# Where the softmax probabilities of an attention step are scaled: from GpSimd to VectorE, directly behind the reciprocal

## The chip, the cores and the metric

The kernel runs on all 8 cores of one Trainium2 chip. Each core does the same program on its own 4 of the 32 batches, with no exchange between cores. The metric is the device time of the slowest core in microseconds (us).

## What is computed

A two-layer decoder on `x` (32 batches of 64 rows, 512 wide) with a context of the same shape. Layer 0 is a linear attention and a mixture of low-rank experts; layer 1 is a grouped attention (32 query heads, 8 key/value heads of 128) and a quantised product. The part in question is the softmax of layer 1, over 128 keys (64 of the context and 64 of the latents):

```python
q, k = rms_norm(q, q_norm_w), rms_norm(k, k_norm_w)
scores = jnp.einsum('bhgqd,bhkd->bhgqk', qg, k) * scale
probs = jax.nn.softmax(scores.astype(jnp.float32), axis=-1)
out = jnp.einsum('bhgqk,bhkd->bhgqd', probs, v)
...
return out @ Wo
```

## The kernel before

Layer 1 runs as 16 attention steps (`AT_STEP`): 8 key/value groups times 2 pairs of batches. All weights and activations that meet in a product are split in a high and a low part, and each product is three matmuls (`three_products`). ScalarE makes the high part of the weights (`kq_high`, `wo_high`), GpSimd the low part of the key and query weights (`kq_low`, L1034, 128x768 a piece, four pieces a group) and VectorE that of the output weights (`wo_low`, L1246).

Every engine has its own list of steps (`PE_ORDER`, `ACT_ORDER`, `DVE_ORDER`, `POOL_ORDER`), issued by `in_order` exactly as written; an engine that waits in one step lets nothing behind it pass. Semaphores tie the lists together.

One attention step i goes through these parts:

- TensorE: `keys_values` (L576; waits until the keys of the step before are scaled), `queries` (L592; waits until the queries of the step before are scaled), `transpose_keys`, `transpose_queries` (L615; waits for the scaled queries), `scores` (L636), later `transpose_probs` (L648), `attend` and `output_project` (both through L1379 to L1381).
- ScalarE: `evacuate` squares and sums the keys, `square_queries` squares the queries, `exp_scores` (L942) makes four exponentials with their sums.
- VectorE: `sum_queries` (L1271), `scale_keys` (L1265), `scale_queries` (L1278), `max_scores` (L1286), `reciprocal_probs` (L1293: the reciprocals of the four sums, 128x4), `probs_low` (L1298), `attended_low` (L1306), `add_output` (L1313).
- GpSimd: `key_root` and `query_root` (two small instructions each, L1040 and L1041), `normalise_probs` (L1059: the 128x512 exponentials times the reciprocals) and `kq_low`.

`normalise_probs` waits for the reciprocals of its step and until the probabilities of the step before are transposed (`pt_done`), since there is one buffer `pn`. `reciprocal_probs` in turn waits until the step before is normalised (`p_normed`). The loads of the next weights are issued on SP's queue when `kq_low` and `wo_low` have freed the raw buffers.

Of the kernel before, what the change touches and what calls it, by code (L numbers as in the profile page):

```python
# [10 lines left out]
ALU = mybir.AluOpType  # L11
# [121 lines left out]
    normalise_probs:2 key_root:4 query_root:4 kq_low:3.1 key_root:5 kq_low:3.2 kq_low:3.3 query_root:5  # L133
    normalise_probs:3 kq_low:4.0 key_root:6 query_root:6 key_root:7 kq_low:4.1 normalise_probs:4 kq_low:4.2
    kq_low:4.3 query_root:7 key_root:8 normalise_probs:5 kq_low:5.0 kq_low:5.1 kq_low:5.2 query_root:8 key_root:9
    normalise_probs:6 kq_low:5.3 query_root:9 key_root:10 normalise_probs:7 kq_low:6.0 kq_low:6.1 query_root:10
    key_root:11 normalise_probs:8 kq_low:6.2 kq_low:6.3 query_root:11 normalise_probs:9 key_root:12 query_root:12
    normalise_probs:10 key_root:13 kq_low:7.0 normalise_probs:11 kq_low:7.1 query_root:13 key_root:14 kq_low:7.2
    kq_low:7.3 key_root:15 query_root:14 normalise_probs:12 normalise_probs:13 query_root:15 normalise_probs:14
    normalise_probs:15 f1_low:0 f1_low:1 f1_low:2 f1_low:3 u_root:0 u_root:1  # L140
"""
# [17 lines left out]
    values_low:5 reciprocal_probs:3 probs_low:2 sum_queries:5 scale_keys:5 add_output:1 scale_queries:5 wo_low:2.0
    attended_low:2 wo_low:2.1 values_low:6 wo_low:2.2 scale_keys:6 sum_queries:6 wo_low:2.3 max_scores:4  # L160
    values_low:7 probs_low:3 reciprocal_probs:4 scale_queries:6 scale_keys:7 add_output:2 attended_low:3
    sum_queries:7 max_scores:5 values_low:8 reciprocal_probs:5 scale_queries:7 probs_low:4 scale_keys:8
    attended_low:4 max_scores:6 probs_low:5 add_output:3 sum_queries:8 wo_low:3.0 wo_low:3.1 reciprocal_probs:6
# [1 line left out]
    sum_queries:9 reciprocal_probs:7 scale_queries:9 values_low:10 probs_low:6 scale_keys:10 max_scores:8
    sum_queries:10 add_output:5 wo_low:4.0 scale_queries:10 values_low:11 reciprocal_probs:8 wo_low:4.1 probs_low:7
    scale_keys:11 attended_low:6 max_scores:9 sum_queries:11 reciprocal_probs:9 scale_queries:11 values_low:12
    wo_low:4.2 add_output:6 wo_low:4.3 max_scores:10 attended_low:7 sum_queries:12 probs_low:8 scale_keys:12
    add_output:7 scale_queries:12 reciprocal_probs:10 attended_low:8 max_scores:11 values_low:13 probs_low:9
    wo_low:5.0 reciprocal_probs:11 scale_keys:13 sum_queries:13 add_output:8 attended_low:9 wo_low:5.1 wo_low:5.2  # L170
    values_low:14 max_scores:12 probs_low:10 scale_keys:14 add_output:9 scale_queries:13 probs_low:11 wo_low:5.3
    wo_low:6.0 attended_low:10 reciprocal_probs:12 sum_queries:14 values_low:15 scale_queries:14 wo_low:6.1
    add_output:10 max_scores:13 attended_low:11 wo_low:6.2 reciprocal_probs:13 wo_low:6.3 probs_low:12
    sum_queries:15 scale_keys:15 add_output:11 scale_queries:15 attended_low:12 max_scores:14 probs_low:13
    wo_low:7.0 wo_low:7.1 reciprocal_probs:14 add_output:12 attended_low:13 max_scores:15 wo_low:7.2 wo_low:7.3
    probs_low:14 reciprocal_probs:15 add_output:13 attended_low:14 f1_weight:0 f1_weight:1 f1_weight:2 f1_weight:3
    probs_low:15 add_output:14 attended_low:15 u_low:0 add_output:15 u_stats:0 u_stats:1 u_low:1 shift:0 shift:1
    last_residual:0 last_residual:1
"""
# [1407 lines left out]
```

## Time and profile before

| | |
|---|---|
| median of 3 runs | 295.75 us (279.75 to 296.12) |
| the profiled execution, time | 278.12 us |
| the same, span from first to last instruction, slowest core | 275.9 us |
| TensorE busy | 256.1 us, 93% |
| VectorE busy | 182.9 us, 66%, 333 instructions |
| ScalarE busy | 187.7 us, 68% |
| GpSimd busy | 153.2 us, 56%, 180 instructions |
| chain that ended last, TensorE's share | 83% |

The times of the profile count from the first instruction of the slowest core. The busy shares are means over stages with different limits; the timeline and the table by stretches show where each engine has room. PE is TensorE, DVE VectorE, ACT ScalarE, POOL GpSimd.

### The profile page before, as it was taken

The page shows a single profiled execution, that of the slowest core. Times are in us where ns is not written, and L with a number is a line of the kernel's source. Part 1 is how long each engine was busy: PE and PEld are TensorE (multiplying, and loading weights), DVE is VectorE, ACT ScalarE, POOL GpSimd, SP SyncE. Part 2 cuts the span into 40 slices and gives each one's busy share as a digit, 9 for nine tenths or more (in the row PEclk, how much of TensorE's full clock was granted, in tenths as well). Part 3 has the DMA queues.
Part 4 walks back from the last instruction along what each step waited for, and adds up shares of the span by engine and source line. Part 5 has one row for each costly group of instructions (what it writes and reads, how often), then busy time and mean ns, then how long its engine had stood idle before and what let it go on. Part 6 is the DMA issues. An engine that isn't in the chain of part 4 may idle for free.

```text
span 275.9 us, 5107 instructions; the slowest of 8 cores (274.4 to 275.9 us)
## 1 busy us (share of the span) xinstructions
PE 256.1 (93%) x1716; PEld 211.1 (77%) x1716; DVE 182.9 (66%) x333; ACT 187.7 (68%) x503; POOL 153.2 (56%) x180
## 2 busy tenths in 40 slices
PE   5699999999986996988999999999999999999795
PEld 5366766599845875877888898888988898888573
DVE  0699999879247446456767754854865586776854
ACT  2276999998654578389788679758755958566500
POOL 1106541665808059688899588847863773423631
PEclk9999999999999998999999999999999999999999
DMA  4999600000000830563455433281207222482002
GB/s 130 274 295 327 234 2 1 2 0 2 2 0 2 245 138 0 151 229 118 138 151 208 151 117 114 71 245 68 80 1 207 101 76 76 102 280 77 5 0 76
DMA packets 9530, 31.03 MB, mean 112 GB/s; under 512 B 1568, under 2 KB 1824, under 8 KB 9504
## 3 DMA queue, kind: packets, MB, share of 16 engines
q1 hardware_dynamic: 9216, 30.17, 35.0%
q10 hardware_dynamic: 288, 0.52, 0.8%
q8 instruction: 14, 0.23, 0.3%
q14 instruction: 12, 0.10, 0.1%
HBM read 30.17 MB, written 0.52 MB: 111 GB/s over the span
## 4 chain that ended last, share of the span: by engine, by line
PE 83%; DVE 4%; POOL 4%; ACT 3%; DMA 3%; issue 2%; SPq 0%; ACTq 0%; POOLq 0%
PE op L1379 5%; PE op L1380 5%; PE op L1381 5%; PE tqp L1379 5%; PE tqp L1381 5%; PE tqp L1380 5%; PE kp L636 5%; PE kp L407 3%; PE qp L1379 3%; PE gmp L442 3%; PE qp L1381 3%; PE qp L1380 3%; PE op L476 3%; PE gmp L1379 3%; PE op L566 3%; PE qp L396 3%
## 5 line engine op out<-in xcount | busy, mean ns | idle before, releaser
L1034 POOL TENSOR_TENSOR l_wkq<-raw_kq,l_wkq 128x768 fp32r<-128x768 f32 x32 | 59.2, 1866 | 15.6 <-ACT l_wkq L887 15.6
L887 ACT ACTIVATE l_wkq<-raw_kq 128x768 fp32r<-128x768 f32 x32 | 26.2, 845 | 2.3 <-DMA raw_kq<-in_l_w 2.0
L1059 POOL TENSOR_TENSOR p_norm<-p_exp,prec 128x512 f32<-128x512 f32 x16 | 17.8, 1113 | 17.6 <-DVE prec L1293 16.5
L1379 PE MATMUL op<-l_wkq,latent_t 128*128 128x512 f32 x64 | 26.5, 414 | 0.9 <-issue 0.9
L1379 PE MATMUL tqp<-l_wo,oT 128*128 128x512 f32 x64 | 25.9, 405 | 1.1 <-issue 0.9
L1380 PE MATMUL op<-l_wkq,latent_t 128*128 128x512 f32 x64 | 25.4, 397 | 0.0
L1381 PE MATMUL op<-l_wkq,latent_t 128*128 128x512 f32 x64 | 25.2, 394 | 0.0
L1381 PE MATMUL tqp<-l_wo,oT 128*128 128x512 f32 x64 | 25.2, 393 | 0.0
L1380 PE MATMUL tqp<-l_wo,oT 128*128 128x512 f32 x64 | 25.1, 392 | 0.0
L1000 POOL TENSOR_TENSOR qn<-qn,qrec 128x1024 f32<-128x1024 f32 x8 | 16.8, 2106 | 13.2 <-DVE qrec L1140 13.2
L942 ACT ACTIVATE p_exp<-kp,bias 128x128 f32<-128x128 f32 x64 | 22.7, 375 | 0.2
L1271 DVE TENSOR_REDUCE q_ss<-q_sq 128x4 f32<-128x512 f32 x16 | 10.9, 684 | 15.0 <-ACT q_sq L915 14.9
L1379 PE MATMUL gmp<-l_wkq,latent_t 128*128 128x256 f32 x64 | 19.2, 301 | 0.5 <-DVE ks L1265 0.4
L1381 PE MATMUL gmp<-l_wkq,latent_t 128*128 128x256 f32 x64 | 18.4, 288 | 0.0
L1380 PE MATMUL gmp<-l_wkq,latent_t 128*128 128x256 f32 x64 | 18.4, 288 | 0.0
L915 ACT ACTIVATE q_sq<-op 128x512 f32<-128x512 f32 x16 | 9.6, 601 | 12.1 <-PE op L1381 12.1
L1041 POOL TENSOR_TENSOR q_r<-q_ms,consts 128x4 f32<-128x4 f32 x16 | 17.0, 1065 | 1.3
L957 ACT ACTIVATE oT<-qp 128x512 fp32r<-128x512 f32 x16 | 9.6, 598 | 10.9 <-PE qp L1381 9.2
L770 ACT ACTIVATE kexp<-kp,knmax 128x512 f32<-128x512 f32 x16 | 10.9, 696 | 8.0 <-DVE knmax L1121 8.0
L1306 DVE TENSOR_TENSOR oT<-qp,oT 128x512 fp32r<-128x512 f32 x16 | 11.0, 688 | 7.6 <-ACT oT L957 7.5
L1313 DVE TENSOR_TENSOR xres<-tqp,xres 128x512 f32<-128x512 f32 x16 | 11.0, 686 | 6.1 <-PE tqp L1381 6.0
L1379 PEld LDWEIGHTS tqp<-l_wo,oT 128*128 128x128 f32 x64 | 12.0, 188 | 3.9 <-issue 1.2
(257 smaller groups left out, 793.9 us busy)
## 6 DMA issues: line engine op xcount, KB each, us to landing
raw_kq<-in_l_w SPq DMA_DIRECT2D x16, 768.0 KB, 6.8
raw_kv<-in_l_w SPq DMA_DIRECT2D x8, 512.0 KB, 12.9
obuf<-in_l_w SPq DMA_DIRECT2D x8, 512.0 KB, 4.1
raw_wo<-in_l_w SPq DMA_DIRECT2D x8, 512.0 KB, 4.8
raw_kq<-in_f_wq SPq DMA_DIRECT2D x3, 256.0 KB, 5.9
raw_kq<-in_f_sc SPq DMA_DIRECT2D x3, 256.0 KB, 7.7
xres<-in_x SPq DMA_DIRECT2D x2, 256.0 KB, 6.2
cn<-in_ctx SPq DMA_DIRECT2D x2, 256.0 KB, 7.7
```

The source lines that it names most:

```text
L636: mm = nc.tensor.matmul(sp_[:, at:at + P], qT[:, b, half * P:(half + 1) * P], keys(i, b), start=True, stop=True)
L887: nc.scalar.activation(kq(group, 0, q * KQ_PIECE, KQ_PIECE), raw_piece(raw_kq, q, KQ_PIECE), ACT.Copy).then_inc(S["kq_high"], 1)
L942: last = nc.scalar.activation(pe_[:, a, :], sp_[:, a * P:(a + 1) * P], ACT.Exp, bias=bias[:, a:a + 1], accum_out=psum_[:, a:a + 1])
L1000: nc.gpsimd.tensor_tensor(heads(qn[:, :, j, :]), heads(qn[:, :, j, :]), spread(qrec[:, p, :, j, :], L0_DH), ALU.mult).then_inc(S["q_norm"], 1)
L1034: nc.gpsimd.tensor_tensor(kq(group, 1, q * KQ_PIECE, KQ_PIECE), raw_piece(raw_kq, q, KQ_PIECE), plain(kq(group, 0, q * KQ_PIECE, KQ_PIECE) ...
L1041: return nc.gpsimd.tensor_tensor(root[:], mean[:], consts[:, 0:n], ALU.pow)
L1059: nc.gpsimd.tensor_tensor(pn[:], pe_[:], spread(prec[:], P), ALU.mult).then_inc(S["p_normed"], 1)
L1306: nc.vector.tensor_tensor(by_batch(oT[:, 1, :, :]), by_head(op), plain(by_batch(oT[:, 0, :, :])), ALU.subtract).then_inc(S["o_split"], 1)
L1313: nc.vector.tensor_tensor(at, yp, at, ALU.add).then_inc(S["y_added"], 1)
L1379: nc.tensor.matmul(out, stationary[0], moving[0], start=first, stop=False)
L1380: nc.tensor.matmul(out, stationary[0], moving[1], start=False, stop=False)
L1381: return nc.tensor.matmul(out, stationary[1], moving[0], start=False, stop=last)
```

## The change

The step `normalise_probs` is taken out of GpSimd's list and put into VectorE's, each of its 16 instances directly behind `reciprocal_probs` of the same number. The operation, its operands and its waits are the same. GpSimd's other steps keep their order, and so do VectorE's. The rest of the program is unchanged.

```diff
 POOL_ORDER
-    key_root:0 kq_low:1.1 kq_low:1.2 key_root:1 kq_low:1.3 query_root:1 key_root:2 kq_low:2.0 normalise_probs:0
-    query_root:2 kq_low:2.1 kq_low:2.2 normalise_probs:1 query_root:3 key_root:3 kq_low:2.3 kq_low:3.0
+    key_root:0 kq_low:1.1 kq_low:1.2 key_root:1 kq_low:1.3 query_root:1 key_root:2 kq_low:2.0 query_root:2
+    kq_low:2.1 kq_low:2.2 query_root:3 key_root:3 kq_low:2.3 kq_low:3.0 key_root:4 query_root:4 kq_low:3.1
...
 DVE_ORDER
-    wo_low:0.1 scale_queries:1 wo_low:0.2 wo_low:0.3 values_low:2 reciprocal_probs:0 scale_keys:2 sum_queries:2
-    scale_queries:2 max_scores:1 probs_low:0 reciprocal_probs:1 sum_queries:3 values_low:3 attended_low:0
+    wo_low:0.1 scale_queries:1 wo_low:0.2 wo_low:0.3 values_low:2 reciprocal_probs:0 normalise_probs:0 scale_keys:2
+    sum_queries:2 scale_queries:2 max_scores:1 probs_low:0 reciprocal_probs:1 normalise_probs:1 sum_queries:3
...
 GpSimd's steps
-            def normalise_probs(i):
-
-                pool.wait_ge(S["prec_ready"], i + 1)
-                at_least(pool, S["pt_done"], i)
-                nc.gpsimd.tensor_tensor(pn[:], pe_[:], spread(prec[:], P), ALU.mult).then_inc(S["p_normed"], 1)
...
 VectorE's steps
+            def normalise_probs(i):
+
+                dve.wait_ge(S["prec_ready"], i + 1)
+                at_least(dve, S["pt_done"], i)
+                nc.vector.tensor_tensor(pn[:], pe_[:], spread(prec[:], P), ALU.mult).then_inc(S["p_normed"], 1)
```

The places in the lists on which the prediction rests, before the change: VectorE has `values_low:2 reciprocal_probs:0 scale_keys:2`, `reciprocal_probs:4 scale_queries:6 scale_keys:7`, `values_low:8 reciprocal_probs:5 scale_queries:7 probs_low:4` and `reciprocal_probs:8 wo_low:4.1 probs_low:7 scale_keys:11`; GpSimd has `key_root:7 kq_low:4.1 normalise_probs:4 kq_low:4.2`, `key_root:8 normalise_probs:5 kq_low:5.0` and `key_root:11 normalise_probs:8 kq_low:6.2 kq_low:6.3` (in the first two with the steps of other numbers between them left out).

## Rows read from the trace of the kernel before

**Rows 1.** The page's first line: the span of the profiled execution.

```profile
span 275.9 us, 5107 instructions; the slowest of 8 cores (274.4 to 275.9 us)
```

**Rows 2.** Ten-us stretches: PE, PEld, DVE, ACT, POOL busy; PE clock, DMA share, GB/s.

```profile
105.00:115.00 10.00, 8.70 (x45) 7.32 (x46) 4.42 (x12) 6.50 (x15) 8.22 (x8) 0.83 0.23 79
...
135.00:145.00 10.00, 10.00 (x58) 8.62 (x57) 6.48 (x14) 7.38 (x21) 8.81 (x10) 1.00 0.63 194
...
245.00:255.00 10.00, 9.91 (x62) 8.61 (x61) 7.97 (x14) 7.30 (x26) 2.08 (x2) 1.00 0.43 141
```

**Rows 3.** Groups by line: count, busy us and mean ns, idle before and its releaser.

```profile
L1059 POOL TENSOR_TENSOR p_norm<-p_exp,prec 128x512 f32<-128x512 f32 x16 | 17.8, 1113 | 17.6 <-DVE prec L1293 16.5 <-PE qp L648 1.1
...
L1174 DVE TENSOR_TENSOR xres<-xres,obuf 128x512 f32<-128x512 f32 x2 | 1.4, 692 | 0.1
```

**Rows 4.** Timeline, step 0: start us, duration us, engine, line, instruction, idle before.

```profile
120.80 0.18 DVE L1293 RECIPROCAL prec<-psums 128x4 f32<-128x4 f32 x1 [1.49 <-ACT p_exp L942]
121.01 0.35 DVE L1265 TENSOR_SCALAR ks<-gmp,k_r 128x128 f32<-128x128 f32 x1
...
121.51 0.35 PE L1379 MATMUL gmp<-l_wkq,latent_t 128*128 128x256 f32 x1 [0.36 <-DVE ks L1265]
```

**Rows 5.** Timeline, step 1.

```profile
127.55 0.18 DVE L1293 RECIPROCAL prec<-psums 128x4 f32<-128x4 f32 x1 [1.54 <-ACT p_exp L942]
...
128.04 0.69 DVE L1271 TENSOR_REDUCE q_ss<-q_sq 128x4 f32<-128x512 f32 x1 [0.31 <-ACT q_sq L915]
...
130.13 0.69 DVE L1278 TENSOR_TENSOR qs<-op,q_r 128x512 f32<-128x512 f32 x1 [0.18 <-POOL q_r L1041]
...
130.88 0.66 PE L622 MATMUL kp<-ident,qs 128*128 128x128 f32 x4
```

**Rows 6.** Timeline, two places where VectorE's wo_low meets a GpSimd instruction.

```profile
115.86 1.02 POOL L1041 TENSOR_TENSOR q_r<-q_ms,consts 128x4 f32<-128x4 f32 x1
...
116.02 0.68 DVE L1246 TENSOR_TENSOR l_wo<-obuf,l_wo 128x512 fp32r<-128x512 f32 x1
...
148.85 1.85 POOL L1034 TENSOR_TENSOR l_wkq<-raw_kq,l_wkq 128x768 fp32r<-128x768 f32 x1
...
149.41 1.83 DVE L1246 TENSOR_TENSOR l_wo<-obuf,l_wo 128x512 fp32r<-128x512 f32 x1
```

**Rows 7.** Timeline, step 4.

```profile
157.61 1.86 POOL L1034 TENSOR_TENSOR l_wkq<-raw_kq,l_wkq 128x768 fp32r<-128x768 f32 x1
...
158.76 0.18 DVE L1293 RECIPROCAL prec<-psums 128x4 f32<-128x4 f32 x1 [0.22 <-ACT p_exp L942]
...
158.85 0.67 DVE L1278 TENSOR_TENSOR qs<-op,q_r 128x512 f32<-128x512 f32 x1
...
159.76 0.39 PE L1379 MATMUL op<-l_wkq,latent_t 128*128 128x512 f32 x1
```

**Rows 8.** Timeline, step 8.

```profile
195.35 0.55 POOL L1041 TENSOR_TENSOR k_r<-k_ms,consts 128x1 f32<-128x1 f32 x1
...
195.96 0.84 ACT L887 ACTIVATE l_wkq<-raw_kq 128x768 fp32r<-128x768 f32 x1
...
196.10 0.18 DVE L1293 RECIPROCAL prec<-psums 128x4 f32<-128x4 f32 x1
...
197.49 0.34 DVE L1265 TENSOR_SCALAR ks<-gmp,k_r 128x128 f32<-128x128 f32 x1
...
198.51 0.37 PE L1379 MATMUL gmp<-l_wkq,latent_t 128*128 128x256 f32 x1
```

**Rows 9.** Timeline, VectorE behind the last reciprocal of the kernel.

```profile
254.10 0.69 DVE L1313 TENSOR_TENSOR xres<-tqp,xres 128x512 f32<-128x512 f32 x1 [0.65 <-PE tqp L1381]
```

**Rows 10.** Timeline, step 5.

```profile
167.22 1.58 ACT L887 ACTIVATE l_wkq<-raw_kq 128x768 fp32r<-128x768 f32 x2
...
167.85 0.18 DVE L1293 RECIPROCAL prec<-psums 128x4 f32<-128x4 f32 x1
...
170.23 0.36 PE L1379 MATMUL qp<-pT,v_first 128*128 128x256 f32 x1
```

More of the change, by code:

```diff
@@ L130 @@
     context_root:4 context_root:5 y_root:1 kq_low:1.0 z_root:1 context_root:6 context_root:7 query_root:0
-    key_root:0 kq_low:1.1 kq_low:1.2 key_root:1 kq_low:1.3 query_root:1 key_root:2 kq_low:2.0 normalise_probs:0
-    query_root:2 kq_low:2.1 kq_low:2.2 normalise_probs:1 query_root:3 key_root:3 kq_low:2.3 kq_low:3.0
[L133 to L140, printed above, removed]
+    key_root:0 kq_low:1.1 kq_low:1.2 key_root:1 kq_low:1.3 query_root:1 key_root:2 kq_low:2.0 query_root:2
+    kq_low:2.1 kq_low:2.2 query_root:3 key_root:3 kq_low:2.3 kq_low:3.0 key_root:4 query_root:4 kq_low:3.1
+    key_root:5 kq_low:3.2 kq_low:3.3 query_root:5 kq_low:4.0 key_root:6 query_root:6 key_root:7 kq_low:4.1
+    kq_low:4.2 kq_low:4.3 query_root:7 key_root:8 kq_low:5.0 kq_low:5.1 kq_low:5.2 query_root:8 key_root:9
+    kq_low:5.3 query_root:9 key_root:10 kq_low:6.0 kq_low:6.1 query_root:10 key_root:11 kq_low:6.2 kq_low:6.3
+    query_root:11 key_root:12 query_root:12 key_root:13 kq_low:7.0 kq_low:7.1 query_root:13 key_root:14 kq_low:7.2
+    kq_low:7.3 key_root:15 query_root:14 query_root:15 f1_low:0 f1_low:1 f1_low:2 f1_low:3 u_root:0 u_root:1
 """
@@ L159 @@
[L159 to L163, printed above, removed]
@@ L164 @@
-    wo_low:3.2 wo_low:3.3 scale_queries:8 values_low:9 max_scores:7 attended_low:5 scale_keys:9 add_output:4
[L165 to L178, printed above, removed]
+    wo_low:0.1 scale_queries:1 wo_low:0.2 wo_low:0.3 values_low:2 reciprocal_probs:0 normalise_probs:0 scale_keys:2
@@ new lines @@
+    sum_queries:2 scale_queries:2 max_scores:1 probs_low:0 reciprocal_probs:1 normalise_probs:1 sum_queries:3
+    values_low:3 attended_low:0 scale_queries:3 scale_keys:3 probs_low:1 max_scores:2 wo_low:1.0 reciprocal_probs:2
+    normalise_probs:2 wo_low:1.1 values_low:4 sum_queries:4 scale_keys:4 wo_low:1.2 wo_low:1.3 attended_low:1
+    scale_queries:4 max_scores:3 add_output:0 values_low:5 reciprocal_probs:3 normalise_probs:3 probs_low:2
+    sum_queries:5 scale_keys:5 add_output:1 scale_queries:5 wo_low:2.0 attended_low:2 wo_low:2.1 values_low:6
@@ new lines @@
+    wo_low:2.2 scale_keys:6 sum_queries:6 wo_low:2.3 max_scores:4 values_low:7 probs_low:3 reciprocal_probs:4
+    normalise_probs:4 scale_queries:6 scale_keys:7 add_output:2 attended_low:3 sum_queries:7 max_scores:5
+    values_low:8 reciprocal_probs:5 normalise_probs:5 scale_queries:7 probs_low:4 scale_keys:8 attended_low:4
+    max_scores:6 probs_low:5 add_output:3 sum_queries:8 wo_low:3.0 wo_low:3.1 reciprocal_probs:6 normalise_probs:6
+    wo_low:3.2 wo_low:3.3 scale_queries:8 values_low:9 max_scores:7 attended_low:5 scale_keys:9 add_output:4
@@ new lines @@
+    sum_queries:9 reciprocal_probs:7 normalise_probs:7 scale_queries:9 values_low:10 probs_low:6 scale_keys:10
+    max_scores:8 sum_queries:10 add_output:5 wo_low:4.0 scale_queries:10 values_low:11 reciprocal_probs:8
+    normalise_probs:8 wo_low:4.1 probs_low:7 scale_keys:11 attended_low:6 max_scores:9 sum_queries:11
+    reciprocal_probs:9 normalise_probs:9 scale_queries:11 values_low:12 wo_low:4.2 add_output:6 wo_low:4.3
+    max_scores:10 attended_low:7 sum_queries:12 probs_low:8 scale_keys:12 add_output:7 scale_queries:12
@@ new lines @@
+    reciprocal_probs:10 normalise_probs:10 attended_low:8 max_scores:11 values_low:13 probs_low:9 wo_low:5.0
+    reciprocal_probs:11 normalise_probs:11 scale_keys:13 sum_queries:13 add_output:8 attended_low:9 wo_low:5.1
+    wo_low:5.2 values_low:14 max_scores:12 probs_low:10 scale_keys:14 add_output:9 scale_queries:13 probs_low:11
+    wo_low:5.3 wo_low:6.0 attended_low:10 reciprocal_probs:12 normalise_probs:12 sum_queries:14 values_low:15
+    scale_queries:14 wo_low:6.1 add_output:10 max_scores:13 attended_low:11 wo_low:6.2 reciprocal_probs:13
@@ new lines @@
+    normalise_probs:13 wo_low:6.3 probs_low:12 sum_queries:15 scale_keys:15 add_output:11 scale_queries:15
+    attended_low:12 max_scores:14 probs_low:13 wo_low:7.0 wo_low:7.1 reciprocal_probs:14 normalise_probs:14
+    add_output:12 attended_low:13 max_scores:15 wo_low:7.2 wo_low:7.3 probs_low:14 reciprocal_probs:15
+    normalise_probs:15 add_output:13 attended_low:14 f1_weight:0 f1_weight:1 f1_weight:2 f1_weight:3 probs_low:15
+    add_output:14 attended_low:15 u_low:0 add_output:15 u_stats:0 u_stats:1 u_low:1 shift:0 shift:1 last_residual:0
@@ L179 @@
+    last_residual:1
 """
```

6 lines of the change are left out of this document (2 added, 4 removed).

## The prediction

> **What bounds the kernel now.** I read the page first, then the table by stretches, then the groups by line of VectorE and GpSimd, and last the timeline around each of the 16 reciprocals. The span is 275.9 us [rows 1]; the profiled execution took 278.12, so 2.2 lie around it. Of the three runs shown one is at 279.75, near it, and the median, 295.75, is 6% above it. My sum is made against 278.12 and holds for runs of that level.
>
> The table by stretches says where a gain or a loss can arise at all. From 135 to 255 us, twelve stretches, TensorE is busy for 10.00 of 10 us, in the last for 9.91 [rows 2]. There it is the bound: what another engine does is worth nothing so long as its result comes before TensorE asks for it, and everything that comes later is added to the end one for one. So the question is not whether VectorE has time (it is busy for 6.5 and 8.0 us of the first and last of these stretches [rows 2]) but whether each thing that it hands to TensorE has as much slack as it is delayed. Only up to 131 us and at the end does TensorE wait often enough that something could be gained.
>
> **The change part by part.** GpSimd loses 16 instructions of 1.113 us, 17.8 us in all, ahead of which it sat idle for 17.6 us, nearly all for the reciprocal [rows 3]. Nothing of this is on TensorE's path inside the full stretches, so I count it as no gain.
>
> VectorE gains 16 instructions. The nearest row with the same shape and two inputs in SBUF, the residual's addition, takes 0.692 us [rows 3]; 16 make 11 us of work. Each waits for its own reciprocal, so it takes the place in time of the instruction that now follows and moves everything behind it by about 0.7 us, until VectorE reaches a wait that it had anyway. No DMA is moved. Behind it in line are whatever steps the list has, and I went through all 16:
>
> Step 0. The scaling of keys starts at 121.01, 0.21 behind the reciprocal, and TensorE waits for just that: it starts at 121.51 after 0.36 of waiting for it [rows 4]. No slack: +0.7.
>
> Step 1. The sum of the squared queries starts at 128.04 because it waits 0.31 for ScalarE. With the multiplication from 127.76 to 128.45 in front it starts 0.4 later. GpSimd's root, the scaling at 130.13 (ends 130.82) and the transposition at 130.88 hang on it with 0.06 us of slack [rows 5]: +0.4. That the transposition of the probabilities can start earlier in this step returns nothing, as what comes behind it still waits for these queries.
>
> Now VectorE and GpSimd get in each other's way. At 149.41 a `wo_low`, which has two inputs in SBUF, starts while a `kq_low` runs on GpSimd (148.85 to 150.70), and it takes 1.83 us, that is until 0.54 behind the other's end [rows 6]. Beside a small root instruction it takes 0.68, as if alone [rows 6]. So a multiplication that meets a running `kq_low` waits for its end and is done 0.54 later.
>
> The Trainium skill, page SBUF — State Buffer, section SBUF: two separate sides, has this as a rule: an instruction of VectorE with two SBUF inputs and a GpSimd instruction that reads SBUF share a port pair, and whichever starts first keeps it for its whole duration. The row with `kq_low` agrees; the row with the small root doesn't, since there VectorE's 0.68 us lie wholly inside the other's 1.02. By the rule in full, roots would hold up the multiplication too, in step 6 above all, and by my reading of that step the sum below would be 0.2 larger; I go by the rows.
>
> Step 4. `kq_low` runs from 157.61 to 159.47. The reciprocal is ready at 158.94, the multiplication therefore ends at about 160.0, and the scaling of queries, which now starts at 158.85 and ends at 159.52, ends at 160.7. `queries:7` starts on TensorE at 159.76 and needs it [rows 7]: +1.0. Without the collision it would be +0.5: 0.7 of delay on 0.24 of slack (159.52 against 159.76).
>
> Step 8. GpSimd's small root ends at 195.90. The next in its list is now `kq_low:6.2`, which no longer has the multiplication in front of it, so it starts before the reciprocal (196.10) is there and runs to about 197.8; the multiplication ends at 198.35. Behind it GpSimd has `kq_low:6.3` waiting (its high part is ready at 196.80), and VectorE has `wo_low:4.1`, again with two inputs in SBUF [rows 8]. Which of the two gets in first no row shows. If VectorE, the chain `wo_low`, `probs_low`, `scale_keys`, which now takes from 196.19 to 197.83, starts at 198.4 and ends at 200.0; `keys_values:12`, now at 198.51, starts then: +1.5. If GpSimd, which has asked for longer, the chain waits for another 1.86 us and ends at 201.7: +3.2. I take GpSimd, since it stands in line first, and keep both for the range. Without any collision the delay of 0.7 is just what `scale_keys` has as slack (197.83 against 198.51), and the step costs nothing.
>
> Of the other steps I charge nothing. In steps 2, 3 and 11 the multiplication collides too (in 11 it also waits for a transposition), but VectorE waits soon behind for ScalarE or TensorE and what it hands on is in time; step 3 is the tightest. In 7, 9, 10, 12, 13 and 14 GpSimd is idle or nearly so, and the delay of 0.7 ends in such a wait. In step 15 it falls into the 0.65 us for which VectorE waits ahead of the addition at 254.10 [rows 9]. The end of the kernel is not touched.
>
> Sum: 0.7 + 0.4 + 1.0 + 3.2 = 5.3 us. 278.12 + 5.3 = 283.4, which is 1.9% above. A measurement of this kernel can tell about 2%, 5.6 us, from no change: the limit is 283.7.
>
> **The rivals.**
>
> Covered. The collisions don't come, because the multiplication, reading its second input from four numbers a row, doesn't wait for GpSimd as `wo_low` does, or because the steps have moved against each other. Then steps 0 and 1 cost 1.1, step 4 0.5 or, where the delay is taken up, nothing, and step 8 nothing: 279.2 to 279.7. For it: no row shows this operation on VectorE. Against it: the only rows of VectorE with two SBUF inputs beside a `kq_low` show the wait.
>
> Slower: `kq_low:5.0` overtakes in step 5. ScalarE's first piece (of the two from 167.22, 1.58 together; one alone takes 0.84 [rows 8]) is ready at about 168.06; the reciprocal ends at 168.03 [rows 10]. Without the multiplication in its list GpSimd takes `kq_low:5.0` as soon as that piece is there. If it gets the port first, the multiplication ends at 168.1 + 1.86 + 0.54 = 170.5, the scaling of queries and `probs_low` behind it take 1.25, and `attend:4`, now at 170.23, starts at about 171.8: +1.6, in all 6.9, 285.0, over the limit. It decides from the point where GpSimd starts before 168.07, where VectorE would. By the rows VectorE is ahead by a few hundredths, so I leave it out of the sum.
>
> Slower: the clock. From 105 to 115 the granted clock is 0.83 of full speed [rows 2], a mix of the two levels, 2.4 GHz and 1.2 GHz for a third of the time, 3.4 us; ahead of that TensorE had several waits in a row. If the wait of 3.2 us in step 8 does the same, the 3.4 us at half speed add 1.7: 285.1, and with step 5 as well 286.7. Against it: this is one single wait behind some 60 us of unbroken work at full clock [rows 2].
>
> Faster by over 2%. Earlier roots and `kq_low` pieces bring weights and queries forward. Against it: from 135 to 255 TensorE has no idle time to win back, and what it waits for in front is set by VectorE, which has more to do.
>
> **How the numbers follow.** The collisions of steps 4 and 8 have 0.55: 283.4 with GpSimd first, 281.7 with VectorE first. Of this 0.18 lies over the limit, since the terms are read to some tenths and the limit is 0.3 away. Covered has 0.22, step 5 0.14, the clock 0.06, faster 0.03. Slower by over 2%: 0.18 + 0.14 + 0.06 = 0.38; within 2%: 0.37 + 0.22 = 0.59; faster 0.03. The range goes from covered, 279.0, to step 5 and clock together, 287.0.
>
> **What would show it.** In the groups by line the multiplication stands on VectorE with a mean clearly over 0.692 us if it waits for GpSimd, with some near 2; at 0.69 the rival covered holds. In TensorE's waits, one of about 3 us (or 1.5) for the scaled keys ahead of `keys_values:12` and one of 1 us for the scaled queries ahead of `queries:7`, and 16 times the transposition of the probabilities without a wait. The stretches between 135 and 255 should lose busy share in those two places alone. I am wrong if TensorE waits in other steps, if VectorE gets in between the two pieces in step 8, or if the loss in the first two steps is taken up by ScalarE's own lag. A wait of TensorE for `transpose_probs` would mean that the path of the softmax itself has grown.

## The result, and the profile after

The changed kernel is slower: 1.0227 times the time before, 95% interval 1.0147 to 1.0306, about 6.3 us. Executions in which part of the cores ran at a clock about a tenth lower (two of four, before and after) are left out, here and in the experiments. The other two of the changed kernel took 285.73 and 286.72 us, inside the predicted range and 2.3 and 3.3 us over the predicted 283.4. The interval excludes no change and reaches to both sides of 2%.

The page of the changed kernel, its first line, VectorE's and GpSimd's busy time among the rest, and the multiplication in the groups by line (before: [rows 1], [rows 3]):

```profile
span 283.6 us, 5107 instructions; the slowest of 8 cores (280.4 to 283.6 us)
...
PE 259.7 (92%) x1716; PEld 213.2 (75%) x1716; DVE 198.3 (70%) x349; ACT 187.5 (66%) x503; POOL 138.3 (49%) x164
...
L1293 DVE TENSOR_TENSOR p_norm<-p_exp,prec 128x512 f32<-128x512 f32 x16 | 15.5, 969 | 0.9 <-PE qp L648 0.4
```

The multiplication takes 969 ns on average, not the 692 of an instruction that is alone: some are held up. VectorE has 15.4 us more to do and GpSimd 14.9 less. Neither number is the loss.

TensorE's waits behind 118 us on core 6, the slowest (line waited for: total, times, longest):

```profile
PE gmp L1379 <- DVE ks L1259: 3.9, 2, 2.8
PE qp L1379 <- DVE pT L1298: 1.5, 2, 1.1
PE op L1379 <- DVE qs L1272: 0.8, 1, 0.8
```

The two waits that were forecast are there: 2.8 us for the scaled keys ahead of `keys_values:12` and 0.8 ahead of `queries:7`; the other 1.1 us for scaled keys are step 0, where before had 0.36 ([rows 4]). The longest wait for the transposed probabilities, 1.1, stands at the end of the kernel and is in before too. On all 8 cores the two forecast waits are 2.8 to 2.9 and 0.8. For the probabilities themselves TensorE waits once on core 6, for 0.4 us at the end of the kernel; the wait of 0.4 that before had for them in step 1 is gone.

The timeline of core 6, steps 4, 5 and 8 and one place at the end (start, duration, engine, line, instruction, idle before):

```profile
158.22 1.85 POOL L1034 TENSOR_TENSOR l_wkq<-raw_kq,l_wkq 128x768 fp32r<-128x768 f32 x1
159.49 1.12 DVE L1293 TENSOR_TENSOR p_norm<-p_exp,prec 128x512 f32<-128x512 f32 x1
161.27 0.50 PE L1379 MATMUL op<-l_wkq,latent_t 128*128 128x512 f32 x1 [0.83 <-DVE qs L1272]
...
169.69 0.69 DVE L1293 TENSOR_TENSOR p_norm<-p_exp,prec 128x512 f32<-128x512 f32 x1
169.77 2.31 POOL L1034 TENSOR_TENSOR l_wkq<-raw_kq,l_wkq 128x768 fp32r<-128x768 f32 x1 [0.47 <-ACT l_wkq L887]
171.02 0.68 DVE L1298 TENSOR_TENSOR pT<-qp,pT 128x512 fp32r<-128x512 f32 x1
...
198.00 1.85 POOL L1034 TENSOR_TENSOR l_wkq<-raw_kq,l_wkq 128x768 fp32r<-128x768 f32 x1
198.24 0.18 DVE L1287 RECIPROCAL prec<-psums 128x4 f32<-128x4 f32 x1
198.45 1.95 DVE L1293 TENSOR_TENSOR p_norm<-p_exp,prec 128x512 f32<-128x512 f32 x1
199.80 2.26 POOL L1034 TENSOR_TENSOR l_wkq<-raw_kq,l_wkq 128x768 fp32r<-128x768 f32 x1
200.32 2.29 DVE L1240 TENSOR_TENSOR l_wo<-obuf,l_wo 128x512 fp32r<-128x512 f32 x1
203.25 0.34 DVE L1259 TENSOR_SCALAR ks<-gmp,k_r 128x128 f32<-128x128 f32 x1
203.74 0.36 PE L1379 MATMUL gmp<-l_wkq,latent_t 128*128 128x256 f32 x1 [2.77 <-DVE ks L1259]
...
258.67 1.15 ACT L897 ACTIVATE l_wo<-raw_wo 128x512 fp32r<-128x512 f32 x2 [1.61 <-DMA raw_wo<-in_l_w]
```

In step 8 `kq_low:6.2` starts 0.45 us ahead of the multiplication, which is done 0.55 behind its end; then GpSimd's next piece goes ahead of VectorE's `wo_low`, and the scaled keys come 5.0 us behind their reciprocal (203.25 less 198.24) where before it was 1.39 ([rows 8]). In step 5 the multiplication is in ahead of `kq_low:5.0` by 0.08 us.

Behind the wait of step 8 stands what was not in the sum. Stretches of 5 us on core 6 (busy time of PE, of PEld, which is TensorE's loading of weights, of DVE, ACT and POOL; granted clock, DMA share, GB/s):

```profile
200.00:205.00 5.00, 2.23 (x18) 1.90 (x17) 4.97 (x7) 1.26 (x3) 2.06 (x1) 1.00 0.19 46
205.00:210.00 5.00, 5.00 (x24) 4.54 (x23) 2.56 (x7) 2.60 (x13) 1.96 (x4) 0.66 0.16 62
```

and on core 1, then for half a microsecond of the wait on core 3:

```profile
205.00:210.00 5.00, 5.00 (x34) 4.47 (x33) 3.43 (x7) 3.06 (x12) 1.75 (x3) 1.00 0.00 2
...
202.70:203.20 0.50, 0.00 (x0) 0.00 (x0) 0.50 (x3) 0.00 (x0) 0.00 (x0) 0.50 0.46 49
```

Core 6 runs at 0.66 of full speed for these 5 us, a mix of 2.4 and 1.2 GHz, and gets 24 matmuls done in them where core 1 gets 34. That is up to 1.7 us lost (0.34 of 5). Cores 0 and 2 lose the same. On cores 3 and 7 the clock is already down while TensorE still waits (on core 3 the matmuls begin again at 203.30), and they lose a little less. Cores 1, 4 and 5, with the same wait, lose nothing there. The spans follow:

```profile
core 1: 280.5 us, clock 0.994
...
core 6: 283.6 us, clock 0.988
```

The clearest account is the time from one reciprocal to a later one, which is the same within 0.2 us on all cores of a kernel unless the clock falls. This table has it for the kernels of this study (us; core 1 unless said otherwise), with the longest wait of TensorE ahead of `keys_values:12` and the number of cores whose clock falls between 195 and 215 us:

| kernel | 0 to 1 | 1 to 2 | 4 to 5 | 5 to 6 | 8 to 10 | wait | cores |
|---|---|---|---|---|---|---|---|
| before | 6.79 | 6.49 | 9.09 | 8.57 | 16.32 | 0 | 0 |
| changed | 7.51 | 6.81 | 10.18 | 8.98 | 19.36 | 2.9 | 5 |
| changed, core 6 | 7.47 | 6.81 | 10.20 | 8.98 | 20.87 | 2.8 | |
| 1: GpSimd waits | 7.46 | 6.87 | 10.19 | 8.97 | 16.47 | 0 | 0 |
| 2: only step 8 | 6.75 | 6.49 | 9.09 | 8.57 | 20.91 | 2.9 | 7 |
| 3: all but step 8 | 7.47 | 6.81 | 10.19 | 8.99 | 16.19 | 0 | 0 |
| 4: `wo_low:4.1` later | 7.51 | 6.81 | 10.21 | 8.98 | 17.09 | 0.7 | 0 |
| 5: the other 11 (core 6) | 6.78 | 6.49 | 9.09 | 8.59 | 16.20 | 0 | 0 |
| 6: four scalars | 7.69 | 7.00 | 10.34 | 13.86 | 20.95 | 3.0 | 8 |
| 7: moved | 6.79 | 8.47 | 9.08 | 8.86 | 16.57 | 0 | 0 |
| 8: long wait | 6.79 | 6.49 | 9.09 | 8.58 | 19.53 | 3.1 | 5 |
| 9: shorter wait | 6.75 | 6.48 | 9.09 | 8.58 | 17.99 | 1.6 | 0 |
| 10: three waits | 7.52 | 6.81 | 9.76 | 8.97 | 16.47 | 0 | 0 |
| 11: order | 6.78 | 7.00 | 9.07 | 8.85 | 16.57 | 0 | 0 |

On core 1, where no clock falls, the changed kernel loses 0.72 + 0.32 + 1.09 + 0.41 + 3.04 = 5.58 us in these five places, and its span is 5.4 us over that of before (280.5 against 275.1). On core 6 step 8 costs 4.74 against the same core before (16.13). That is 1.6 more than on cores 4 and 5 (19.3 from reciprocal 8 to 10), which kept their clock; on cores 3 and 7 (20.6) it is 1.3 more.

### The profile page after: what moved, and what is told of

The parts are those of the page before. It is cut to its first block, busy times and chain, and to the rows that moved or that the text cites. A ratio compares the mean times of both kernels' runs of the same rounds, so it can differ in the third digit from the quotient of the medians.

```text
span 283.6 us, 5107 instructions; the slowest of 8 cores (280.4 to 283.6 us)
## 1 busy us (share of the span) xinstructions
PE 259.7 (92%) x1716; PEld 213.2 (75%) x1716; DVE 198.3 (70%) x349; ACT 187.5 (66%) x503; POOL 138.3 (49%) x164
## 4 chain that ended last, share of the span: by engine, by line
PE 73%; DVE 7%; ACT 6%; DMA 5%; issue 4%; SPq 2%; POOL 1%; DVEq 0%; ACTq 0%; POOLq 0%
PE op L1379 5%; PE op L1381 5%; PE op L1380 5%; PE tqp L1379 4%; PE tqp L1380 4%; PE tqp L1381 4%; PE kp L407 3%; PE kp L636 3%; DMA raw_wo<-in_l_w 3%; PE gmp L1379 3%; PE gmp L442 3%; PE qp L1379 3%; PE op L476 3%; PE gmp L1381 3%; PE op L566 3%
## 5 line engine op out<-in xcount | busy, mean ns | idle before, releaser
L1034 POOL TENSOR_TENSOR l_wkq<-raw_kq,l_wkq 128x768 fp32r<-128x768 f32 x32 | 60.2, 1896 | 20.4 <-ACT l_wkq L887 20.4
L1040 POOL TENSOR_TENSOR q_ms<-q_ss,consts 128x4 f32<-128x4 f32 x16 | 4.0, 248 | 39.2 <-DVE q_ss L1265 39.2
L1379 PE MATMUL gmp<-l_wkq,latent_t 128*128 128x256 f32 x64 | 18.7, 293 | 4.0 <-DVE ks L1259 3.9
L1381 PE MATMUL gmp<-l_wkq,latent_t 128*128 128x256 f32 x64 | 18.0, 281 | 0.0
L1380 PE MATMUL gmp<-l_wkq,latent_t 128*128 128x256 f32 x64 | 17.9, 279 | 0.0
L1293 DVE TENSOR_TENSOR p_norm<-p_exp,prec 128x512 f32<-128x512 f32 x16 | 15.5, 969 | 0.9 <-PE qp L648 0.4
L1379 PEld LDWEIGHTS gmp<-l_wkq,latent_t 128*128 128x128 f32 x64 | 12.1, 188 | 4.7 <-issue 4.3
L950 ACT ACTIVATE pT<-qp 128x512 fp32r<-128x512 f32 x16 | 9.6, 601 | 8.8 <-PE qp L648 4.6
```

What stands on the lines that cost most here:

```text
L1034: nc.gpsimd.tensor_tensor(kq(group, 1, q * KQ_PIECE, KQ_PIECE), raw_piece(raw_kq, q, KQ_PIECE), plain(kq(group, 0, q * KQ_PIECE, KQ_PIECE) ...
L1293: nc.vector.tensor_tensor(pn[:], pe_[:], spread(prec[:], P), ALU.mult).then_inc(S["p_normed"], 1)
L1379: nc.tensor.matmul(out, stationary[0], moving[0], start=first, stop=False)
L1380: nc.tensor.matmul(out, stationary[0], moving[1], start=False, stop=False)
L1381: return nc.tensor.matmul(out, stationary[1], moving[0], start=False, stop=last)
```

## The experiments

Theory: what is lost is lost in five steps, where VectorE hands something on with less slack than it is delayed, and most of it where the multiplication meets a `kq_low` that GpSimd, no longer multiplying itself, starts ahead of it; the wait this gives in step 8 then lets the clock fall. Two things delay VectorE there: a meeting, in which its instruction is held up by one that runs on GpSimd, and the place in line, by which everything behind the multiplication in VectorE's list comes 0.7 us later. The rival: VectorE simply has too much to do, and each of the 16 multiplications costs its share.

**1. GpSimd waits at its former places.**

```diff
+            def await_probs(i):
+                pool.wait_ge(S["p_normed"], i + 1)
 POOL_ORDER of before, with normalise_probs:i replaced by await_probs:i
```

> The changed kernel, only that GpSimd waits for each multiplication at the 16 places of its list where it multiplied before; it does nothing there. Theory A (VectorE is held up because GpSimd no longer has the multiplication in its own line, so that its next kq_low starts ahead of it): in step 8 the multiplication takes 0.69 us instead of 1.95, wo_low:4.1 0.7 to 1.2 instead of 2.29, keys_values:12 waits for the scaled keys under 0.5 us instead of 2.8, and the clock of 0.83 behind that wait is gone on all cores. Step 4 stays as it is (kq_low:4.1 stands ahead of the multiplication there): 0.8 us of wait at queries:7. What is left is steps 0, 1 and 4, 0.7 + 0.3 + 1.1: about 2.2 us over the kernel before, profiled 280 to 281.5. Theory B (the 11 us of work that VectorE has more, in line, make the loss): no change against the changed kernel, 284 to 286, and the wait in step 8 stays over 1.5 us.

Measured: ratio 1.0107 (1.0071 to 1.0143), profiled execution 283.27. The timeline of step 8 (core 1):

```profile
201.15 0.69 DVE L1299 TENSOR_TENSOR p_norm<-p_exp,prec 128x512 f32<-128x512 f32 x1
201.76 0.69 DVE L1246 TENSOR_TENSOR l_wo<-obuf,l_wo 128x512 fp32r<-128x512 f32 x1
201.92 2.23 POOL L1036 TENSOR_TENSOR l_wkq<-raw_kq,l_wkq 128x768 fp32r<-128x768 f32 x1 [1.19 <-DVE p_norm L1299]
...
203.09 0.34 DVE L1265 TENSOR_SCALAR ks<-gmp,k_r 128x128 f32<-128x128 f32 x1
203.58 0.35 PE L1385 MATMUL gmp<-l_wkq,latent_t 128*128 128x256 f32 x1
```

Neither instruction of VectorE is held up any more, `keys_values:12` does not wait, no clock falls behind it, and 8 to 10 is back at 16.47. VectorE has just as much to do as in the changed kernel. Theory A holds in step 8. The time itself is 2 to 3 us over what was expected: before took 280.2 in these runs, not 278.1, and the slowest core of the profiled execution, core 1, loses time twice in front of step 0, which most cores do once (core 6 loses as much). Its stretches there:

```profile
85.00:95.00 10.00, 7.22 (x39) 6.51 (x38) 5.85 (x11) 4.89 (x12) 3.84 (x11) 0.71 0.46 115
95.00:105.00 10.00, 9.16 (x55) 7.59 (x55) 3.27 (x11) 5.58 (x15) 2.62 (x3) 0.95 0.40 151
105.00:115.00 10.00, 7.60 (x45) 6.68 (x44) 5.47 (x13) 8.41 (x24) 8.91 (x15) 0.83 0.22 68
```

The clock is under full speed in all three; in the profiled execution of before each core has one such fall there ([rows 2] is one), in later ones up to five cores have two, and some of these falls are twice as long. The kernels of this study differ only behind this point, but it makes every single time uncertain: over all the cores profiled the first reciprocal comes anywhere from 119.1 to 124.6 us.

**2. Only step 8, and 3. all but step 8.** The multiplication of step 8 alone on VectorE; and the changed kernel with that of step 8 alone put back:

```diff
 # 2, to the kernel before
 POOL_ORDER  - key_root:11 normalise_probs:8 kq_low:6.2     + key_root:11 kq_low:6.2
 DVE_ORDER   - reciprocal_probs:8 wo_low:4.1                + reciprocal_probs:8 normalise_probs:8 wo_low:4.1
 # 3, to the changed kernel: the same two lines the other way round
```

> The kernel before, with the multiplication of step 8 alone on VectorE, directly behind its reciprocal; the other 15 stay on GpSimd. Theory A (two places make most of the loss, step 8 the larger): one step gives about half of the whole loss: TensorE waits 2.5 to 3 us for the scaled keys ahead of keys_values:12, and on the cores where the clock falls behind that wait another 1.3 us; 281.5 to 283.5 by profile, 3 to 4.7 us over the kernel before. Theory B (the loss adds up over 16 steps): 1/16 of it, about 0.4 us, 278.5 to 280, not to be told from the kernel before.

> The changed kernel, with the multiplication of step 8 alone put back on GpSimd. Theory A: what is left is 0.7 (step 0) + 0.3 (step 1) + 1.1 (step 4) + 0.4 (step 5), 2.5 us over the kernel before, and no clock under 0.95 of full speed between 195 and 215 us, as no wait of over 1 us is left there: profiled 280 to 282. Theory B (accumulated): 15/16 of the loss, 284 to 285.5. If the clock falls all the same, it doesn't hang on the wait in step 8.

Measured: 1.0123 (1.0022 to 1.0224) and 1.0072 (1.0034 to 1.0109), that is 3.4 and 2.0 us; profiled 284.20 and 281.72. One multiplication of 16 makes over half of the loss; by the times alone the intervals would leave this open, by the table it is 4.6 of the 7.1 us that a core with a fall of the clock loses (core 6's row). In the second, TensorE waits 2.8 to 2.9 us on every core and the clock falls on seven of eight; on core 1, 8 to 10 is 4.6 longer than before, 3.0 of which a core without the fall has too (core 0: 195.51 to 214.81, 19.30). The third has none of it, and all its loss is in the other four places of the table. 3.4 + 2.0 is 5.4; the whole change costs 6.3, and the intervals leave the difference open.

**4. `wo_low:4.1` later.**

```diff
 DVE_ORDER
-    reciprocal_probs:8 normalise_probs:8 wo_low:4.1 probs_low:7 scale_keys:11 attended_low:6
+    reciprocal_probs:8 normalise_probs:8 probs_low:7 scale_keys:11 wo_low:4.1 attended_low:6
```

> The changed kernel, with one step of VectorE's list moved: wo_low:4.1 stands behind scale_keys:11 instead of between the multiplication of step 8 and probs_low:7. Theory A (2.29 us of the wait are wo_low held up by kq_low:6.3, which GpSimd gets in ahead of it, the rest is the held up multiplication itself): the multiplication still takes about 1.95, the scaled keys come 2.3 us earlier and keys_values:12 waits 0.3 to 0.9 us instead of 2.8. If the fall of the clock hangs on the length of the wait it is gone on most cores: 281.5 to 282.5; if any wait there brings it, 283 to 284. Theory B (keys_values:12 waits because VectorE has too much to do there, whichever step is last): the wait stays over 2 us, 285.

Measured: 1.0116 (1.0041 to 1.0191), profiled 283.13. The timeline of core 6:

```profile
200.46 1.95 DVE L1293 TENSOR_TENSOR p_norm<-p_exp,prec 128x512 f32<-128x512 f32 x1
202.44 0.69 DVE L1298 TENSOR_TENSOR pT<-qp,pT 128x512 fp32r<-128x512 f32 x1
...
203.31 1.33 DVE L1240 TENSOR_TENSOR l_wo<-obuf,l_wo 128x512 fp32r<-128x512 f32 x1
203.54 0.36 PE L1379 MATMUL gmp<-l_wkq,latent_t 128*128 128x256 f32 x1 [0.70 <-DVE ks L1259]
```

The multiplication is held up as before, but the wait is 0.7 instead of 2.8, and 8 to 10 loses 0.77 instead of 3.04. Of the 2.3 us between them about 0.7 are `wo_low` itself, which no longer stands ahead of the scaled keys (0.69 where nothing holds it up, experiment 1); the other 1.6 are the second meeting, `wo_low` behind `kq_low:6.3` (2.29 in the changed kernel). The clock falls on no core.

**5. The other 11 multiplications.** Those of steps 2, 3, 6, 7 and 9 to 15 on VectorE, the rest as before:

```diff
 POOL_ORDER of before without normalise_probs:2 :3 :6 :7 :9 ... :15
 DVE_ORDER of the changed kernel without normalise_probs:0 :1 :4 :5 :8
```

> The kernel before, with the multiplications of the 11 steps 2, 3, 6, 7 and 9 to 15 on VectorE and those of steps 0, 1, 4, 5 and 8 left on GpSimd. Theory A (a multiplication costs only where what VectorE hands to TensorE has less slack than it is delayed; in these 11 steps it has more): TensorE's waits behind 118 us as in the kernel before, 0 to 0.5 us over it, 278 to 279.5. Theory B (the loss goes with the work that VectorE has more): 11/16 of the 6.3 us, about 4, 282 to 283.

Measured: two executions that count, 280.52 and 281.98, beside 279.0 to 281.5 of before, too few for an interval. The places decide: every stretch of the table is that of before within 0.12 us, and TensorE's waits behind 118 us on core 6 are those of before within 0.1. In steps 2, 3 and 11 the multiplication is held up, as forecast (1.27, 1.79 and 1.75 us), and still nothing is lost. Eleven multiplications, 7.6 us of work at 0.692, cost nothing that the trace shows. The rival falls.

**6. Four instructions with a scalar each.**

```diff
-                nc.vector.tensor_tensor(pn[:], pe_[:], spread(prec[:], P), ALU.mult).then_inc(S["p_normed"], 1)
+                for a in range(4):
+                    last = nc.vector.tensor_scalar(pn[:, a, :], pe_[:, a, :], prec[:, a:a + 1], None, ALU.mult)
+                last.then_inc(S["p_normed"], 1)
```

> The changed kernel, each multiplication made as four instructions of 128 columns, with one column of the reciprocals as a scalar to each row, so that each has one tensor in SBUF as input and not two. Theory A (it is the second SBUF input that makes VectorE wait for GpSimd): none of the four is held up beside a kq_low, 0.9 to 1.3 us for the four; in step 8 they end by 199.6 in the frame of the changed kernel, wo_low:4.1 is then held up by kq_low:6.2 alone and goes ahead of kq_low:6.3, and keys_values:12 waits 0.4 to 1.0 us instead of 2.8, with no fall of the clock there; steps 0, 1, 4 cost as in the changed kernel or 0.2 to 0.4 more each: 281.5 to 283. Theory B (any f32 work of VectorE out of SBUF is held up): the first of the four takes 1.3 us or more beside a kq_low, the wait in step 8 stays at 2.8 or grows: 285 to 287.

Measured: 1.0437 (1.0399 to 1.0475), 12 us; profiled 292.60. Theory A is wrong. The timeline of core 6 in step 5, and a step where GpSimd is idle:

```profile
169.54 4.04 DVE L1294 TENSOR_SCALAR p_norm<-p_exp,prec 128x128 f32<-128x128 f32 x4
169.62 3.68 POOL L1034 TENSOR_TENSOR l_wkq<-raw_kq,l_wkq 128x768 fp32r<-128x768 f32 x2 [0.47 <-ACT l_wkq L887]
...
174.36 1.11 PE L622 MATMUL kp<-ident,qs 128*128 128x128 f32 x4 [3.27 <-DVE qs L1272]
...
251.61 0.88 DVE L1294 TENSOR_SCALAR p_norm<-p_exp,prec 128x128 f32<-128x128 f32 x4
```

Four instructions of one SBUF tensor each take 0.88 us alone and 4.04 beside two `kq_low` pieces: they are held up like one with two, and at three more points GpSimd can get in between. In step 5 it did so behind the first of the four, for 3.7 us, and TensorE waited 3.3; the one instruction of the changed kernel, which was in by the same 0.08 us, was through before. The clock fell on all 8 cores around the end of that wait and again in step 8. The Trainium skill has this in two places: VectorE: DVE Perf Modes, section Mode 2×_2P — use both read ports for one tensor, says that a `tensor_scalar` from SBUF to SBUF may read its one tensor through both ports, and SBUF — State Buffer, section SBUF: two separate sides, counts such an instruction among those that exclude GpSimd. The trace agrees with the second (0.88 against 4.04); no run here shows which ports are used.

**7. Moved, and 11. order.** All on VectorE, later in its list in the steps that cost something, GpSimd waiting as in the first:

```diff
 DVE_ORDER (to the first experiment)
-    reciprocal_probs:0 normalise_probs:0 scale_keys:2          (both)
+    reciprocal_probs:0 scale_keys:2 normalise_probs:0
-    reciprocal_probs:1 normalise_probs:1 sum_queries:3 values_low:3 attended_low:0 scale_queries:3    (7 alone)
+    reciprocal_probs:1 sum_queries:3 normalise_probs:1 values_low:3 scale_queries:3 attended_low:0
-    normalise_probs:4 scale_queries:6 scale_keys:7             (both)
+    scale_queries:6 scale_keys:7 normalise_probs:4
-    normalise_probs:5 scale_queries:7                          (both)
+    scale_queries:7 normalise_probs:5
-    normalise_probs:8 wo_low:4.1 probs_low:7 scale_keys:11     (both)
+    wo_low:4.1 probs_low:7 scale_keys:11 normalise_probs:8
-    normalise_probs:13 wo_low:6.3                              (7 alone)
+    wo_low:6.3 normalise_probs:13
```

> All multiplications on VectorE as in the changed kernel, but in the steps that cost something they stand a few places later in VectorE's list, behind what TensorE asks for first: 0 behind scale_keys:2, 1 behind sum_queries:3 (and attended_low:0 behind scale_queries:3), 4 behind scale_keys:7, 5 behind scale_queries:7, 8 behind scale_keys:11, 13 behind wo_low:6.3; and GpSimd waits for each at its former places, as in the first experiment. Theory A (only place and order cost, not the work): TensorE waits behind 118 us as in the kernel before, +-0.3 us in all; 277.5 to 279.5, the same as before and no faster, since TensorE is full from 135 to 255 us either way. Theory B (the 11 us of work cost something wherever they stand): 1 us or more over the kernel before, at new waits for the scaled keys, the scaled queries or the transposed probabilities.

> As the seventh experiment, with step 1 put back as the changed kernel has it (multiplication 1 directly behind its reciprocal, attended_low:0 ahead of scale_queries:3) and 13 too; later in VectorE's list stand only the multiplications 0, 4, 5 and 8, and GpSimd waits for all 16 at its former places. Theory A (the 1.4 us which the seventh experiment still lost between the reciprocals of steps 1 and 2 come from my move of step 1 alone): the wait of 0.9 us at transpose_probs:1 is gone, steps 0, 4 and 8 cost 0.2 us or less each, 1 and 5 0.3 each: 0.6 to 1.0 us over the kernel before, 278.5 to 279.8. Theory B (the work itself costs, wherever it stands): 2 us or more over it, 280 or more.

Measured: 1.0083 (1.0049 to 1.0117), profiled 282.74, and 1.0041 (0.9985 to 1.0097), profiled 281.37. In the seventh, steps 0 and 4 are those of before and 1 to 2 is 2.0 longer, 0.5 of which comes back by step 4 (24.20 us from reciprocal 2 to 4 where before has 24.72). There the move was mine and bad:

```profile
128.77 0.69 DVE L1270 TENSOR_REDUCE q_ss<-q_sq 128x4 f32<-128x512 f32 x1 [0.75 <-ACT q_sq L916]
129.37 0.68 DVE L1298 TENSOR_TENSOR p_norm<-p_exp,prec 128x512 f32<-128x512 f32 x1
...
130.11 0.66 PE L649 MATMUL qp<-ident,p_norm 128*128 128x128 f32 x4 [0.86 <-DVE p_norm L1298]
130.13 0.20 POOL L1041 TENSOR_TENSOR q_ms<-q_ss,consts 128x4 f32<-128x4 f32 x1 [2.30 <-DVE p_norm L1298]
```

GpSimd's wait for the multiplication stands ahead of the root of the queries, so the root now waits 0.7 us for a multiplication that it doesn't need. With step 1 put back (the eleventh) the loss is 0.5 there, 0.3 in step 5, 0.25 in step 8, about 1.0 us, and 0.4% is measured. The work stands on VectorE in full and costs a sixth of what it cost. No experiment points to a version that is faster than before: from 135 to 255 us before has no wait to give back ([rows 2]).

**8. A long wait, and 9. a shorter one, without the change.** The kernel before; VectorE writes the scaled keys of step 11 ten (six) times more, the same values:

```diff
+                for _ in range(10 if i == 11 else 0):
+                    link(nc.vector.tensor_scalar(ks[i % 2][:], kvp[:, 0:P], k_r[:], None, ALU.mult))
                 nc.vector.tensor_scalar(ks[i % 2][:], kvp[:, 0:P], k_r[:], None, ALU.mult).then_inc(S["k_scaled"], 1)
```

> The kernel before, multiplications on GpSimd, with VectorE writing the scaled keys of step 11 ten times more (the same values) before it signals them, so that keys_values:12 waits about 2.8 us for them without any multiplication on VectorE and without a meeting with GpSimd. Theory A (the fall of TensorE's clock behind step 8 comes from TensorE's wait alone): on most of the 8 cores the granted clock falls between 195 and 215 us to about 0.83 over 10 us, matmuls 1.5 times as long for 3.4 us, the slowest core 2.8 + 1.3 to 1.7 us later than before: 281.5 to 283. Theory B (it belongs to what VectorE and GpSimd do there): the clock stays at 1.00 and the loss is 2.8 us, 280.5 to 281.5.

> The kernel before, with the scaled keys of step 11 written six times more instead of ten, so that keys_values:12 waits about 1.5 us for them. Theory A (the length of one wait decides whether the clock falls behind it, and it decides between 0.7 us, where no core fell, and 2.8, where five to eight of 8 did): some number of cores between, each with 1.3 to 1.7 us lost behind the wait, or none; the wait itself 1.3 to 1.9 us on all cores: 279.5 to 281 where none falls, 281 to 282.5 where some do. Theory B (any wait of over 1 us there brings it): five or more of 8 cores.

Measured: 1.0213 (1.0136 to 1.0289), profiled 288.01, and 1.0028 (1.0007 to 1.0049), profiled 281.59. With the long wait the clock falls on cores 0, 3, 4, 6 and 7. Core 6, then core 3, of the long wait:

```profile
195.00:200.00 5.00, 2.48 (x13) 1.82 (x11) 4.65 (x13) 1.92 (x4) 4.87 (x3) 1.00 0.38 108
200.00:205.00 5.00, 4.38 (x24) 4.41 (x25) 3.10 (x7) 1.50 (x8) 2.32 (x4) 0.66 0.01 3
...
205.00:210.00 5.00, 4.36 (x20) 4.39 (x21) 3.12 (x7) 1.51 (x8) 1.76 (x4) 0.50 0.02 3
210.00:215.00 5.00, 5.00 (x27) 4.39 (x26) 1.96 (x4) 2.05 (x7) 1.31 (x3) 0.82 0.00 0
```

and core 1 of the shorter:

```profile
200.00:205.00 5.00, 5.00 (x34) 4.50 (x33) 3.09 (x7) 2.79 (x13) 3.25 (x6) 1.00 0.01 3
```

The wait alone brings the fall; no multiplication of VectorE, and no meeting with GpSimd, is needed. Cores 3 and 7 fell for twice as long and lost 2.9 us (22.4 from reciprocal 8 to 10, against 19.5 without a fall; the others with one lost 1.6). Part of why this kernel took from 284.9 to 288.5, and not the 281.5 to 283 expected, stands in front: in the profiled execution these two cores also reach the first reciprocal 3 to 5 us later than the others (124.6 and 124.3). Behind 1.6 us of wait no core fell, and only the wait itself is lost (8 to 10: 1.67). The ratio gives less, 0.8 us (0.2 to 1.4); why, no run shows.

**10. Three waits.** The changed kernel, GpSimd waiting for the multiplication ahead of `kq_low:4.1`, `kq_low:5.0` and `kq_low:6.2` alone:

```diff
 POOL_ORDER
-    key_root:7 kq_low:4.1 ... key_root:8 kq_low:5.0 ... key_root:11 kq_low:6.2
+    key_root:7 await_probs:4 kq_low:4.1 ... key_root:8 await_probs:5 kq_low:5.0 ... key_root:11 await_probs:8 kq_low:6.2
```

> The changed kernel, with GpSimd waiting for the multiplication in three steps only: in step 4 ahead of kq_low:4.1, in step 5 ahead of kq_low:5.0, in step 8 ahead of kq_low:6.2. Theory A (in step 4 half of the loss is the meeting with kq_low:4.1, the other half the place in line): the multiplication of step 4 takes 0.69 us instead of 1.12, queries:7 waits 0.3 to 0.5 us for the scaled queries instead of 0.8; step 8 as in the first experiment, under 0.3; left are steps 0, 1 and 5 with 0.7, 0.3 and 0.4: about 2 us over the kernel before, 279.5 to 281. Theory B (the three waits only move kq_low to where it holds up something else): new waits of TensorE of over 0.5 us for the weights or for wo_low, 281 or more.

Measured: 1.0045 (1.0004 to 1.0085), profiled 282.26. Step 4 in the timeline:

```profile
162.10 0.69 DVE L1298 TENSOR_TENSOR p_norm<-p_exp,prec 128x512 f32<-128x512 f32 x1
162.71 0.68 DVE L1277 TENSOR_TENSOR qs<-op,q_r 128x512 f32<-128x512 f32 x1
162.87 1.84 POOL L1035 TENSOR_TENSOR l_wkq<-raw_kq,l_wkq 128x768 fp32r<-128x768 f32 x1 [2.02 <-DVE p_norm L1298]
...
163.45 0.50 PE L1384 MATMUL op<-l_wkq,latent_t 128*128 128x512 f32 x1 [0.39 <-DVE qs L1277]
```

The multiplication is not held up, 0.39 us of the wait stay, and 4 to 5 loses 0.67 where the changed kernel loses 1.09: 0.42 for the meeting, 0.67 for the place in line. No new wait stands anywhere. Three waits in GpSimd's list take more than half of the loss away.

## Why the prediction was wrong, and where it was right

**Step by step.** Forecast and measured on a core without a fall of the clock: step 0, 0.7 and 0.72; step 1, 0.4 and 0.32; step 4, 1.0 and 1.09; step 8, 3.2 and 3.04; sum of the forecast 5.3, span of core 1 5.4 over before. That the two sums are so near is in part luck: the four places measure 5.17, and the 5.4 contains step 5, which was charged nothing. Steps 4 and 8 have experiments of their own (10; 1 to 4); that the 0.72 of step 0 is the place in line is shown by the eleventh, where it is gone, while in the first, with the same lists up to there but for this one place, it is still 0.67; step 1 has only the table, where it comes and goes with the multiplication (experiments 2 and 5 against 3 and 10).

**Who gets in first** in step 8 was left to a choice: "I take GpSimd, since it stands in line first". The choice came true: it was GpSimd, and experiment 4 gives 1.6 us for it, where 1.7 lay between the two forecasts. In step 4 the meeting was forecast at 0.5 and the place in line at 0.5; they are 0.42 and 0.67.

**The step that failed is the clock.** It stood among the rivals, with about the right price (+1.7, where 1.3 to 1.6 was lost) and the right place, and was given 0.06 because it would be "one single wait behind some 60 us of unbroken work". That the work before the wait was unbroken did not protect it: five of 8 cores fell in the changed kernel, seven in experiment 2, and experiment 8 has the fall from the wait alone. The second half of the mistake is the metric. It is the slowest core, so if the fall comes on any of 8 cores it is in the time. 283.4 + 1.7 is 285.1, as the rival says; the executions took 285.7 and 286.7. The base was low as well: 278.12 is the lowest time of before shown anywhere here, and in the experiments its medians are 280.0 to 280.6.

**A step was charged nothing that cost something.** Of the other steps I wrote "I charge nothing", and of step 5 I considered only whether `kq_low:5.0` gets in first. It did not, in the changed kernel; experiment 6 shows what that would have been. But `probs_low:4` stands behind the multiplication and the scaled queries, and it empties the tile that `transpose_probs:5` writes next. On core 1 `transpose_probs:5` starts 2.37 us behind the reciprocal where before it was 2.02, and in the changed kernel that is 0.14 behind the end of `probs_low:4`; this is most of the 0.41:

```profile
170.47 0.68 DVE L1298 TENSOR_TENSOR pT<-qp,pT 128x512 fp32r<-128x512 f32 x1
171.26 0.42 PEld L648 LDWEIGHTS qp<-ident,p_norm 128*128 128x128 f32 x4 [0.24 <-issue]
171.29 0.63 PE L648 MATMUL qp<-ident,p_norm 128*128 128x128 f32 x4
```

I followed what VectorE hands on to be read, and not what it frees to be written. The trace points there; no run tried it by itself.

**The tail was charged nothing** and on core 6 it cost 0.9: ScalarE waits 1.61 us for a load that SP issued at 250.10, and 0.7 of it comes back by the end. Some cores of before wait for the same load too (up to 0.7 us), and cores 1, 4 and 5 of the changed kernel don't; whether the change makes it later was not tried.

**The odds.** With the likeliest case at 1.9% and its limit 0.3 us away, every term left out (clock, step 5, tail) was a cost and none a gain, and still "within 2%" got 0.59. The measured 2.27% lies over the limit, though its interval reaches below.

**The rival covered** falls: the multiplication, reading four numbers a row as its second input, is held up (1.12 and 1.95 us). The rule of the Trainium skill that was weighed against the rows (page SBUF — State Buffer, section SBUF: two separate sides) agrees with the meetings with `kq_low`. Beside the small root of step 6 the multiplication takes 0.69 us in the changed kernel, as I had read from the rows and not by the rule in full; there GpSimd's root takes 1.34 instead of 1.02.

## What to carry to other kernels

Where work is moved from one engine to another that shares something with it, look at what the first engine does in the time set free: here GpSimd's next instruction went ahead of the moved one, and three waits in its list give back more than half of the loss. Go through the steps behind the new one twice, once for what they hand on and once for the buffers they empty. And where the time is that of the slowest core, a wait of some 3 us on TensorE has to be priced with its length and a fall of the clock: here the wait brought the fall on 33 of 40 occasions, and one core is enough.
